# A four-layer gated transformer on one core: closing attention slots laced with the first experts, weight splits and transfers reordered

**Profile.** One profiled execution on the slowest core, in us unless ns is written; L12 is line 12 of the kernel. 1 busy time (PEld: TensorE's weight loads), 2 busy tenths in 40 slices (PEclk: granted clock), 3 DMA queues, 4 the chain that ended last, 5 costly groups with the idle time before them and its releaser, 6 DMA issues.

```text
span 1446.8 us, 28822 instructions
## 1 busy us (share of the span) xinstructions
PE 1272.6 (88%) x11554; PEld 1074.2 (74%) x11554; DVE 865.2 (60%) x2074; ACT 573.1 (40%) x1063; POOL 477.7 (33%) x557
## 2 busy tenths in 40 slices
PE   5999999987789999998876765889989799988997
PEld 4788888876678888887655543678877677767997
DVE  6877566762564565655567667755656455534674
ACT  3444344434343333233565422145541455542322
POOL 4533444325664233244254344111111221110232
PEclk9999999998999999999698768899999999987998
DMA  6010000021312121121400000000000000000000
GB/s 226 1 59 1 15 2 1 1 95 43 119 45 74 46 74 59 60 69 42 147 2 2 1 1 1 1 16 17 17 17 1 1 16 17 16 2 1 15 16 30
DMA packets 21797, 49.49 MB, mean 34 GB/s; under 512 B 4824, under 2 KB 11744, under 8 KB 20896
## 3 DMA queue, kind: packets, MB, share of 16 engines
q1 hardware_dynamic: 21664, 47.64, 9.6%
HBM read 45.40 MB, written 2.23 MB: 33 GB/s over the span
## 4 chain that ended last, share of the span: by engine, by line
PE 64%; issue 12%; DVE 9%; POOL 4%; ACT 4%; POOLq 4%; DVEq 2%; DMA 1%; SPq 0%; ACTq 0%
PE d_bank L1072 13%; PE a_bank L1072 10%; PE s_pair L1072 7%; PE t_pair L1072 5%; PE t_pair L1250 4%; PE s_pair L1378 3%; PE t_pair L1378 3%; POOLq L1030 3%; PE s_pair L1242 2%; PE a_bank L1296 2%; PE t_pair L1327 2%; PE s_pair L1327 2%; DVE xn L1848 2%; PE a_bank L1281 1%; PE d_bank L1206 1%
## 5 line engine op out<-in xcount | busy, mean ns | idle before, releaser
L1937 DVE TENSOR_REDUCE cmxs<-s_pair 128x8 f32<-128x1024 f32 x96 | 117.1, 1220 | 67.1 <-PE s_pair L1242 66.2
L1250 PE MATMUL t_pair<-work_q,work_k 32*128 32x128 f32 x1536 | 149.5, 312 | 0.0
L1242 PE MATMUL s_pair<-work_k,work_q 32*128 32x256 f32 x768 | 113.5, 414 | 33.2 <-DVE cmxs L1937 17.0
L1250 PEld LDWEIGHTS t_pair<-work_q,work_k 32*128 32x128 f32 x1536 | 125.5, 201 | 2.1
L945 POOL TENSOR_TENSOR work_k_r<-work_k,work_k_r 128x512 fp32r<-128x512 f32 x56 | 72.3, 1291 | 157.1 <-ACT work_k_r L1650 157.1
L977 POOL TENSOR_TENSOR prob<-prob,rden 128x512 f32<-128x512 f32 x64 | 66.7, 1044 | 168.5 <-DVE rden L1954 168.5
L1242 PEld LDWEIGHTS s_pair<-work_k,work_q 32*128 32x128 f32 x768 | 74.0, 196 | 48.4 <-DVE cmxs L1937 25.1
L1247 PE MATMUL t_pair<-c_hi 12*128 12x128 bf16 x768 | 88.3, 226 | 2.3 <-ACT c_hi L1577 2.0
L1650 ACT ACTIVATE work_k_r<-work_k 128x512 fp32r<-128x512 f32 x56 | 35.4, 632 | 137.1 <-DVE work_k L2047 126.7
L924 POOL TENSOR_TENSOR rstds<-nv,minus_half 128x4 f32<-128x4 f32 x31 | 33.7, 1086 | 160.2 <-DVE nv L1836 160.1
L1008 POOL TENSOR_TENSOR c_hi<-cmxs,ones 128x16 bf16<-128x16 f32 x48 | 10.9, 227 | 215.6 <-DVE cmxs L1937 215.4
(11 more groups left out here) (599 smaller groups left out, 4099.4 us busy)
## 6 DMA issues: line engine op xcount, KB each, us to landing
x_hi<-coef_rows SPq DMA_DIRECT2D x16, 512.0 KB, 3.7
c_hi<-coef_rows SPq DMA_DIRECT2D x16, 512.0 KB, 3.7
ctxT<-in_ctxT SPq DMA_DIRECT2D x10, 512.0 KB, 3.5
w_ffn<-in_w SPq DMA_DIRECT2D x3, 1024.0 KB, 7.3
w_ffn<-in_w SPq DMA_DIRECT2D x1, 2304.0 KB, 8.7
work_v<-in_ctx SPq DMA_DIRECT2D x4, 512.0 KB, 3.8
w_ffn<-in_we SPq DMA_DIRECT2D x1, 2048.0 KB
out<-x SPq DMA_DIRECT2D x4, 512.0 KB, 3.0
```

Source lines behind the costliest of these rows:

```text
L1242: mm_s = pe.matmul(s_pair[:, e, f * 256:(f + 1) * 256].rearrange("p (e k) -> p e k", e=2), qT[strip(r), f, seq], kTm[strip(r), f, :, seq], ...
L1250: mm_t = pe.matmul(t_pair[:, e, m * P:(m + 1) * P], kTm[strip(r), f, m % 2, seq_t], qT[strip(r), f, seq_t], start=False, stop=True)
L1937: dve.tensor_reduce(cmxs[:, j // 2 % 2, 2 * (j % 2):2 * (j % 2) + 2, :], s_pair[:, :, :].rearrange("p e (m k) -> p e m k", m=4), AX.X, ALU.max
```

**Starting point.**

- median of three runs: 1456.24 us
- the profiled execution: its own time, span: 1448.48 us, 1446.8 us
- PE / PEld busy: 88% / 74%
- DVE / ACT / POOL busy: 60% / 40% / 33%
- chain that ended last: PE 64%, issue 12%, DVE 9%, POOL 4%, ACT 4%
- mean granted TensorE clock: 0.939

**Task.**

```
q = layernorm(x) @ Wq;  k, v = ctx @ Wk, ctx @ Wv   # 16 heads of 64
scores = where(tril, q k^T / 8, -1e30);  attn = softmax(scores)
x = x + tanh(g_xattn[0]) * concat(attn v) @ Wo
xt = layernorm(x)
c = top-4 of 16 experts in the best 2 of 4 groups, softmax weights
a = silu(xt @ w1[e]) * (xt @ w3[e])
y = sum_e c[:, e] * (a @ w2[e]);  z = silu(xt @ ws1) * (xt @ ws3) @ ws2
x = x + tanh(g_ffn[0]) * (y + z)
...                                        # layers 1 to 3
```

**Patch.** The attention's last slot of the last group, and the two slots that drain it, are issued in phase 1, with the hidden products of experts 0, 1 and 2 between their value product and their output projection. The key and query products of the last slot go one slot later. On GpSimd the normalisation of the probabilities (now a stage of its own, `p0`) comes after the head split in every slot of phase 0. The high parts of the weights w1 and w3 are made six experts ahead instead of four; those of w2 get a stage `w2` and a semaphore of their own, two experts ahead, and VectorE instead of GpSimd makes their low parts. The transfer of w2 waits for the last query product. The coefficients of experts 4 to 7 are fetched ahead of the last two weight transfers. The context's moments and quantisation come up to two experts later.

```diff
-EARLY = 4
+EARLY = 6
...
     if tile:
-        order += [("e0", 2 * e + 1, n)]
...
+        order += [("p0", 2 * e, n), ("e0", 2 * e + 1, n), ("p0", 2 * e + 1, n)]
...
-RANK0 = {k: n for n, k in enumerate(("sp", "s0", "t", "e0", "av0", "al", "k0", "q0", "v0", "wo0", "osum", "mk"))}
+RANK0 = {k: n for n, k in enumerate(("sp", "s0", "t", "e0", "av0", "al", "p0", "e1", "p1", "k0", "q0", "v0", "wo0", "osum", "mk"))}
...
-        ahead[7] = [("w", 2), ("w", 3)]
...
-    for t in range(T0):
+    kind = lambda e: e[0][0] + "1" if e[0] in ("e0", "p0") and e[1] % 2 else e[0]
+    for t in range(T0 - 1 if part == "last" else T0):
...
+        if part == "last" and t in (T0 - 3, T0 - 2):
+            moved = [("k0", T0 - 1, 0), ("q0", T0 - 1, 0)]
+            merged = [e for e in merged if e not in moved] + moved * (t == T0 - 2)
+        order += sorted(merged, key=lambda e: RANK0[kind(e)]) + ahead.get(t, [])
...
         if part == "first":
-            close = head_slot(T0 + 1, NG - 1)
-            order = (hidden(0) + head_slot(T0, NG - 1) + hidden(1) + [s_ for s_ in close if s_[0] not in ("wo0", "osum")]
-                     + hidden(2) + [s_ for s_ in close if s_[0] in ("wo0", "osum")])
+            tail = [head_slot(t, NG - 1) for t in (T0 - 1, T0, T0 + 1)]
+            ends = [[e for e in slot_ if e[0] in ("wo0", "osum")] for slot_ in tail]
+            order = []
+            for k, slot_ in enumerate(tail):
+                order += [e for e in slot_ if e not in ends[k]] + hidden(k)[0:2] + ends[k] + hidden(k)[2:]
+                order += ([("w", 2), ("w", 3)], [("w", 4), ("w2", 0)], [("w", 5), ("w2", 1)])[k]
         for e in range(NE0):
             if part == "first" and EARLY + e < NE0:
                 order.append(("w", EARLY + e))
+            if part == "first" and e + 2 < NE0:
+                order.append(("w2", e + 2))
             order += hidden(e + 3)
-            if 2 <= e < 2 + GB:
-                order.append(("qm", e - 2))
-            if e in (6, 8, 9):
-                order.append(("qc", (6, 8, 9).index(e) + 1))
+            if 4 <= e < 4 + GB:
+                order.append(("qm", e - 4))
+            if 8 <= e < 11:
+                order.append(("qc", e - 7))
...
             sp.wait_ge(d_full, st.d("v0", GB - 1, 1, 0) + 1)
-            sp.dma_start(w2, t["w2"]).then_inc(w_in["ffn"], 16)
             sp.dma_start(w13[:, MIDDLE:LAST], t["w13"][:, MIDDLE:LAST]).then_inc(w_in["ffn_middle"], 16)
+            sp.wait_ge(a_full, st.a("q0", T0 - 1, 0) + 1)
+            sp.dma_start(w2, t["w2"]).then_inc(w_in["w2"], 16)
...
-            sp.wait_ge(o_full, NG)
             half = (LAST + NE0) // 2
-            sp.dma_start(w13[:, LAST:half], t["w13"][:, LAST:half]).then_inc(w_in["ffn_last"], 16)
-            sp.dma_start(w13[:, half:], t["w13"][:, half:]).then_inc(w_in["ffn_last"], 16)
             if phases > 2:
-
+                spread_pair(0, 2)
+                sp.wait_ge(o_full, NG)
                 sp.dma_start(ctxn, t["ctx"][0:GB].rearrange("b p f -> p b f")).then_inc(ctxn_in, 16)
+                spread_pair(0, 3)
+                sp.dma_start(w13[:, LAST:half], t["w13"][:, LAST:half]).then_inc(w_in["ffn_last"], 16)
+                sp.dma_start(w13[:, half:], t["w13"][:, half:]).then_inc(w_in["ffn_last"], 16)
...
                     pool.wait_ge(w_hi, e + 1)
-                    pool.tensor_tensor(w13_lo[:, e], w13[:, e], w13_hi[e].bitcast(F32), ALU.subtract)
-                    pool.tensor_tensor(w2_lo[:, e], w2[:, e], w2_hi[e].bitcast(F32), ALU.subtract).then_inc(w_split, 1)
+                    pool.tensor_tensor(w13_lo[:, e], w13[:, e], w13_hi[e].bitcast(F32), ALU.subtract).then_inc(w_split, 1)
...
-                    if stage == "e0":
+                    if stage == "p0":
                         c, n = at

                         pool.wait_ge(rden_ready, chunk(st, c, n) + 1)
...
                         pe.wait_ge(act_split, expert(st, e) + 1)
+                        if st.part == "first":
+                            pe.wait_ge(w2_split, e + 1)
...
+                    elif stage == "w2":
+
+                        e, = at
+                        dve.wait_ge(w2_up, e + 1)
+                        tt(w2_lo[:, e], w2[:, e], w2_hi[e].bitcast(F32), ALU.subtract).then_inc(w2_split, 1)
```

More of the change, by code:

```diff
@@ L198, in head_slot @@
     if tile:
-        order += [("e0", 2 * e + 1, n)]
-    if 0 <= e + LEAD0 < T0:
+        order += [("p0", 2 * e, n), ("e0", 2 * e + 1, n), ("p0", 2 * e + 1, n)]
+    if 0 <= e + LEAD0 < T0 and True:
         order += [("k0", e + LEAD0, n), ("q0", e + LEAD0, n)]
@@ L242, in first_attention @@
         merged = [e for n in sorted(now) for e in now[n]]
-        early = [e for e in merged if e[0] == "e0" and e[1] % 2 == 0]
-        rank = lambda e: RANK0[e[0]] - (0.5 if e in early else 0) if e[0] != "e0" or e in early else RANK0["al"] + 0.5
-        order += sorted(merged, key=rank) + ahead.get(t, [])
+        if part == "last" and t in (T0 - 3, T0 - 2):
+            moved = [("k0", T0 - 1, 0), ("q0", T0 - 1, 0)]
+            merged = [e for e in merged if e not in moved] + moved * (t == T0 - 2)
+        order += sorted(merged, key=lambda e: RANK0[kind(e)]) + ahead.get(t, [])
     return order
@@ L677, in flamingo_kernel @@
         raw1_in, wsum_ready, raw1_read, small_in = sem("raw1_in"), sem("wsum_ready"), sem("raw1_read"), sem("small_in")
-        w_in = {k: sem(f"{k}_in") for k in ("ffn", "ffn_middle", "ffn_last", "rows",
+        w_in = {k: sem(f"{k}_in") for k in ("ffn", "w2", "ffn_middle", "ffn_last", "rows",
                                               "late")}
@@ L693, in flamingo_kernel @@
         head_split = sem("head_split")
+        w2_up, w2_split = sem("w2_up"), sem("w2_split")
         w_hi, w_split, w3_hi, w3_split = sem("w_hi"), sem("w_split"), sem("w3_hi"), sem("w3_split")
@@ L865, in _ @@
                         coefficients(i, step_of(1, i - 1).a("ct") + 1)
-                    for two in range(2 if i == 0 else 0, E0 // 2):
+                    for two in range(4 if i == 0 else 0, E0 // 2):
                         spread_pair(i, two)
@@ L1190, in _ @@
                         j, n = at
-                        scored = st if n == 0 else step_of(0, st.i + 1)
+                        if ("s0", 2 * j, n) in st.seg.kd:
+                            scored, g = st, n
+                        elif n == 1:
+                            scored, g = step_of(0, st.i + 1), 0
+                        else:
+                            scored, g = step_of(1, 0), NG - 1
                         for e in range(2):
-                            bank = open_d(scored, "s0", 2 * j + e, 0)
+                            bank = open_d(scored, "s0", 2 * j + e, g)
                             pe.matmul(bank[:, :].rearrange("p (b k) -> p b k", b=GB), ident_r[:, :],
@@ L1631, in _ @@
                         e, = at
-                        act.wait_ge(w_in["ffn"], 32)
+                        act.wait_ge(w_in["ffn"], 16)
                         if e >= MIDDLE:
@@ L1636, in _ @@
                             act.wait_ge(w_in["ffn_last"], 32)
-                        act.activation(w13_hi[e], w13[:, e], ACT.Copy)
-                        act.activation(w2_hi[e], w2[:, e], ACT.Copy).then_inc(w_hi, 1)
+                        act.activation(w13_hi[e], w13[:, e], ACT.Copy).then_inc(w_hi, 1)
+                    elif stage == "w2":
+                        e, = at
+                        act.wait_ge(w_in["w2"], 16)
+                        act.activation(w2_hi[e], w2[:, e], ACT.Copy).then_inc(w2_up, 1)
                     elif stage == "w3":
```

**After the run.** Faster: a run takes 1.1% less time than it did.

The changed kernel takes 1439.47 us (median of four runs, 1437.94 to 1441.73) against 1456.21 us for the kernel before on the same chip: a ratio of 0.9889, 95% interval 0.9859 to 0.9919. It is 16.7 us faster.

What follows compares the result with a forecast made beforehand. TensorE was taken to bound the kernel, with only its 28.1 us idle and lowered clock between 300 and 440 us to win. Terms 9 + 5.6 + 3 + 4 - 3, about 19 us, gave 1437 us, range 1430 to 1449 us.

Steps and rivals of the forecast that it cites:

- The head split's waits: Output projections at 300 to 440 us: waits for GpSimd's split of the head outputs fall from 15.2 to about 6 us.
- The feared cost in the steady slots: First attention's 32 slots: normalised probabilities come late, each steady slot waits 1 us; with stalled first experts, some 1470 us.
- The 5.60 us gap at 377.32 us: TensorE's longest wait at expert matmuls, after a 10.19 us coefficient transfer; issuing coefficients first removes 5.6 us.
- Smaller gaps: At 300 to 440 us: weight splits three experts ahead and GpSimd freed of 0.74 us per expert take 3 us.
- quantisation and 18 more subtractions: Later quantisation steps and 18 added VectorE subtractions fit in VectorE's idle time, as TensorE has no gap in other groups.
- The clock: At 300 to 440 us, mean granted clock 0.93: fewer gaps keep it up, about 10 us at most, 4 counted.
- The late w2 transfer: Second expert matrices (8.7 us) hold up coefficient rows; first expert's act split delays a head split, projection waits 3 us more.

**Why the prediction was right, and where it was wrong.**

1437 us was forecast with 1430 to 1449 us; the kernel takes 1439.47 us against 1456.21 us (ratio 0.9889, interval 0.9859 to 0.9919), 16.7 us less where 19 us were forecast.

**Main cause.** TensorE, which is busy all the time on both sides of the change, stood idle for 28.1 us between 300 us and the end of the first expert group, and now for 15.4 us. The larger part is the cover that an expert's hidden products give to the output projections' wait for GpSimd's head split. With those products put behind the projections again, all else kept, the projections waited 15.8 us in place of 3.6 us, the changed part (from the third group's output sum to the end of the first expert group) took 170.9 us against 159.3 us (175.4 us before the change), and the kernel 1452.22 us (ratio 0.9966). The smaller part is the end of a gap in the first experts: with the weight splits four experts ahead and the coefficients of experts 4 to 7 behind the last weight transfers again, the changed part took 165.3 us (ratio 0.9917, interval 0.9899 to 0.9936), against 159.6 us (0.9877, 0.9860 to 0.9893) with the splits alone put back.

**The head split's waits** were to fall from 15.2 to about 6 us. They fell to 3.6 us. Part of that is the other cover, the key and query products of the last slot that now go one slot later: the projection that they stand ahead of waited 4.04 us before and does not wait now, while the projection a slot earlier waits 2.73 us in place of 1.59 us. That is about 2.9 us, read from the two traces; no run took this move out alone. That GpSimd makes the head split ahead of the normalisation is itself worth 1 to 3 us: with the old order the ratio was 0.9911 (its interval overlaps that of the changed kernel), the changed part took 0.6 us longer, the groups ahead of it 0.7 us, and a wait of 0.9 us in the first group came back. The feared cost in the steady slots did not come: TensorE was busy for 140 of 140 us at 160 to 300 us.

**The 5.60 us gap at 377.32 us** was put down to one coefficient transfer of 10.19 us behind the last weight loads, to be removed by sending the coefficients first. It went, but this step missed its cause. With the coefficients behind the weights again TensorE had no gap there, though VectorE waited 3.88 us for the transfer, and the ratio was 0.9884. With only the splits back to four experts ahead, 1.35 us of it were left, and the ratio was 0.9877. With both, a gap of 4.44 us returned, and it ended as GpSimd's weight split did. The transfer reached TensorE only through GpSimd's order: an act split that waited for the coefficients stood ahead of a weight split that TensorE needed at once. GpSimd's rows in the kernel before show the same chain:

```profile
372.89 1.27 POOL L945 TENSOR_TENSOR work_k_r<-work_k,work_k_r 128x512 fp32r<-128x512 f32 x1 [5.71 <-ACT work_k_r L1650]
...
375.09 1.27 POOL L940 TENSOR_TENSOR w_ffn_r<-w_ffn,w_attn_r 128x512 fp32r<-128x512 f32 x1
376.32 0.91 POOL L941 TENSOR_TENSOR w_ffn_r<-w_ffn,w_attn_r 128x256 fp32r<-128x256 f32 x1
```

The act split (L945) waited 5.71 us, the weight split behind it ended at 377.23 us, and TensorE started at 377.32 us. Either remedy was enough, so the two are not to be added.

**Smaller gaps, 3 us to be won.** This step failed. Behind the last output sum the idle time fell from 12.9 to 7.0 us, 5.9 us, of which the one gap is 5.6 us. The splits six experts ahead did do their part: with them four ahead again, all else kept, gaps of 1.2 to 2.4 us that end at GpSimd's weight splits came back, TensorE was idle for 9.6 us behind the last output sum in place of 7.0 us, and that stretch took 83.4 us in place of 80.9 us (the ratio, 0.9877, does not show it). But new waits took the gain: 3.2 us for the routing coefficients of VectorE's gate at 417.6 us, 2.3 us at 385.5 us and 1.4 us at 389.9 us. The forecast held that quantisation and 18 more subtractions fit in VectorE's idle time. VectorE was busy for 60.3 of 80.8 us there, 46.1 of 88.3 us before. With the w2 subtractions on GpSimd again it was 47.1 of 79.3 us and the kernel took 1435.80 us (ratio 0.9855). The gate's wait stayed (4.60 us), so it isn't due to those subtractions. With the splits four ahead again it was gone, although the later quantisation and the subtractions were still there: VectorE was done with the gate about as long after the last output sum (69.3 us; 68.6 us in the changed kernel), but TensorE came to it later, behind a gap of 2.35 us at a weight split. TensorE's rows in the changed kernel, then in that one:

```profile
417.60 0.60 PE L1402 MATMUL a_bank<-ident,coefs 128*16 128x128 f32 x4 [3.21 <-DVE coefs L2030]
```

```profile
413.43 0.47 PE L1080 MATMUL a_bank<-head_out_r,prob_r 128*128 128x512 f32 x1 [2.35 <-issue]
...
416.24 0.60 PE L1402 MATMUL a_bank<-ident,coefs 128*16 128x128 f32 x4
```

So VectorE's gate is what TensorE waits for next once the splits are early. In VectorE's order 4.1 us of the context's quantisation stand between the gate's steps (406.68 to 410.84 us); whether the wait shrinks with the quantisation earlier wasn't tried.

**The clock** was to give back 4 us. Estimated from the mean granted clock of the two stretches, the shortfall was 59.0 x 0.12 + 88.3 x 0.04 = 10.6 us before and 48.9 x 0.10 + 80.8 x 0.04 = 8.1 us after: about 2.5 us. The gaps that are left are still followed by time at the lower of the two levels, 1.2 GHz: behind the one of 4.24 us the granted clock was 0.50 from 336 to 340 us, behind those of 2.73 and 3.21 us 0.60 (309 to 313 us) and 0.67 (418 to 421 us).

**The late w2 transfer** was to cost 3 us, by the coefficients, through GpSimd, at a projection. The size was near, the place wrong. The write of 32 KB took 5.5 us behind 2,304 KB on the same queue, and TensorE stood for 4.24 us at the second expert's product, behind ScalarE's copy of the transposes, which stood in ScalarE's order behind the first expert's act copy and two weight copies; the projection behind it waited under 1 us. With the w2 transfer issued behind the coefficients the write took 1.6 us, the stall 1.77 us, the changed part 155.6 us in place of 159.3 us, and the kernel 1436.89 us (ratio 0.9859). The Trainium skill (DMA: Bandwidth & Descriptors, section on queues, rings and completion order) says that on each of the DMA engines descriptors are consumed in ring order; the 5.5 and 1.6 us agree with that.

So the sum came near partly by luck, by errors that partly cancel: 3.6 us where 6 were left, against no gain from the smaller gaps, 1.5 us less from the clock, and 1 us more for the late transfer. In the traces it reads: 12.7 us of idle time and 2.5 us of clock; the rest of the 17.6 us by which the first expert group ends earlier is mostly the 1.4 us by which the kernel already leads at the third group's output sum (270.4 against 271.9 us). Of these 0.7 us lie ahead of the first group's output sum. In the kernels whose order is the same up to there it came between 116.2 and 119.2 us, so that half may be chance.

**What to carry to other kernels.**

When an engine works its list in order, look at what stands ahead of the instruction that ends a wait: a late transfer or a slow engine reaches the bottleneck through whatever shares that list, and making the needed item earlier cures it as well as making the late one early. Put independent matmuls between a product and the consumer that waits for another engine's pass over it; here 2.8 us of products per slot were worth more (11.6 us in three slots) than every reordering of transfers (at most 6 us). Behind a wait that is removed stands the next one: here the gate's. A small write that others wait for should be issued ahead of a large load on the same queue.

**What the runs showed of the hardware.**

VectorE's product of two SBUF operands lasts longer when a GpSimd pass over 128x512 or more of SBUF runs beside it; the product that reads PSUM does not. In the kernel after, the first product without and then with a GpSimd subtraction under way, which ran from 351.84 us for 1.47 us, and the second product (L2071) with a GpSimd product under way:

```profile
331.80 0.69 DVE L2062 TENSOR_TENSOR work_q<-work_q,x_hi 128x512 f32<-128x512 f32 x1 [4.20 <-DMA x_hi<-coef_rows]
...
352.08 1.78 DVE L2062 TENSOR_TENSOR work_q<-work_q,c_hi 128x512 f32<-128x512 f32 x1
...
650.68 0.69 DVE L2071 TENSOR_TENSOR work_k<-d_bank,work_q 128x512 f32<-128x512 f32 x1
```

```profile
351.84 1.47 POOL L949 TENSOR_TENSOR w_ffn_r<-w_ffn,w_attn_r 128x512 fp32r<-128x512 f32 x1
...
650.00 2.35 POOL L918 TENSOR_TENSOR work_v<-xn,qs 128x1024 f32<-128x1024 f32 x1
```

The first of them takes 0.69 us alone and 1.78 us here, and ends 0.55 us behind GpSimd's. The second takes 0.69 us, though GpSimd is busy from 650.00 to 652.35 us; all 64 of its kind lie between 0.691 and 0.694 us. The Trainium skill (SBUF — State Buffer, section on the two separate sides) says that a VectorE operation with two SBUF inputs and a GpSimd operation that reads SBUF take turns on one exclusive pair of ports; the rows agree in the main, though 0.55 us is less than the 0.69 us that a full turn would take. That fits what work moved from GpSimd to VectorE cost here: the 18 subtractions take 0.42 us at best, but lay between 0.42 and 1.43 us each, 15.0 us in all.
